# Graph and expert layers on one core: where GpSimd's adding scatters and bucket scatters stand, and how the last row tiles are ordered

## The diff under test

GpSimd's order in a row tile's turn was: gathers of the first group, bucket scatters of tile i-2, gathers of the second group, two adds together. It is now: gathers of the first group, one add, gathers of the second group, bucket scatters of tile i-1, one add. The sync queue waits for the loads of a pair of expert tiles in another order (both weights, then both token loads). The row loop ends two turns sooner on every engine; the last two row tiles are taken together, with expert tiles 36 and 37 between their steps, and what is left runs in the loop of the remaining tiles. GpSimd, not the sync queue, writes the padding. VectorE chooses the last tiles two at a time between the rows that it takes back. The wait for `rank_taken` in `products` takes the number given, and `logits` waits for it too. ScalarE's order changes in the same way and is left out here.

```diff
--- before.py
+++ after.py
@@ -51,6 +51,7 @@
     NQ = SLOTS // Q
     LEAD = 6
     EARLY = 2 * (NT + 1 - LEAD)
+    FIRST = EARLY - 4
     SURE = -(-2 * N // P)
     MT = (2 * N + E * (P - 1)) // P
     TRASH = NROW
@@ -232,21 +233,23 @@
             sp.wait_ge(pool_step, 6)
             sp.dma_start(out[TRASH:TRASH + P, :], pad[:, 0:D]).then_inc(trash_out, 16)
 
-            for i in range(NT + 1):
+            for i in range(NT - 1):
                 if i >= 1:
                     store(i - 1)
                 a, b = tiles_of(i + 1)
-                if a is not None and b < EARLY:
+                if a is not None:
                     weights(a)
+                    weights(b)
                     tokens(a)
                     tokens(b)
-                    weights(b)
-
-            sp.wait_ge(pads_ready, 2)
-            for e in range(E):
-                r = sp.value_load(pad_row[0:1, e:e + 1], min_val=0, max_val=PAD_AT - P)
-                sp.dma_start(buckets[ds(r, P), :], pad[:, :]).then_inc(pads_out, 16)
-            for a in range(EARLY, SURE):
+
+            store(NT - 2)
+            store(NT - 1)
+            weights(FIRST + 2)
+            weights(FIRST + 3)
+            tokens(FIRST + 2)
+            tokens(FIRST + 3)
+            for a in range(FIRST + 4, SURE):
                 weights(a)
                 tokens(a)
             for a in range(SURE, MT):
@@ -344,20 +347,26 @@
                     out=out, out_offset=bass.IndirectOffsetOnAxis(ap=y_idx[:, k:k + 1], axis=0),
                     in_=y[:, k * D:(k + 1) * D], in_offset=None, compute_op=ALU.add).then_inc(m_sum, 16)
 
-            for i in range(NT + 1):
-                if 2 * i < NG:
-                    gathers(2 * i)
-                if i >= 2:
-                    to_buckets(i - 2)
-                if 2 * i + 1 < NG:
-                    gathers(2 * i + 1)
-                a = tiles_of(i - 1)[0]
+            for i in range(NT - 1):
+                a, b = tiles_of(i - 1)
+                gathers(2 * i)
                 if a is not None:
-                    if a:
-                        add_rows(a - 1)
                     add_rows(a)
+                gathers(2 * i + 1)
+                if i >= 1:
+                    to_buckets(i - 1)
+                if b is not None:
+                    add_rows(b)
+            gathers(NG - 1)
+            add_rows(FIRST - 2)
+            to_buckets(NT - 2)
+            add_rows(FIRST - 1)
             to_buckets(NT - 1)
-            for a in range(EARLY - 3, SURE):
+            pool.wait_ge(pads_ready, 2)
+            for e in range(E):
+                r = pool.value_load(pad_row[0:1, e:e + 1], min_val=0, max_val=PAD_AT - P)
+                pool.dma_start(buckets[ds(r, P), :], pad[:, :]).then_inc(pads_out, 16)
+            for a in range(FIRST, SURE):
                 add_rows(a)
             pool.wait_ge(m_sum, 16 * SURE)
             for a in range(SURE, MT):
@@ -667,22 +676,19 @@
             for g in range(2):
                 for k in range(CG):
                     one_hot(g, k)
-            for i in range(NT + 1):
+            for i in range(NT - 1):
                 a = tiles_of(i)[0]
                 if i >= 1:
-                    zn_scale_of(i - 1, 2 * i + 2 if i < NT else NG)
+                    zn_scale_of(i - 1, 2 * i + 2)
                 else:
                     for k in range(CG):
                         one_hot(2, k)
-                if 2 * i < NG:
-                    add_group(2 * i)
+                add_group(2 * i)
                 if a:
                     rows_back(a - 1)
                 if i >= 1:
                     route(i - 1, 2 * i + 3)
                     places(i - 1)
-                    if i == NT:
-                        break
                     na, nb = tiles_of(i + 1)
                     if na is not None:
                         next_tile(na)
@@ -690,26 +696,36 @@
                 else:
                     for k in range(CG):
                         one_hot(3, k)
-                if 2 * i + 1 < NG:
-                    add_group(2 * i + 1)
+                add_group(2 * i + 1)
                 n = with_bias(i)
                 if a is not None:
                     rows_back(a)
                 x1_and_z(i, n)
 
+            zn_scale_of(NT - 2, NG)
+            n = with_bias(NT - 1)
+            add_group(NG - 1)
+            x1_and_z(NT - 1, n)
+            rows_back(FIRST - 1)
+            route(NT - 2, NG)
+            zn_scale_of(NT - 1, NG)
+            places(NT - 2)
+            next_tile(FIRST + 2)
+            next_tile(FIRST + 3)
+            route(NT - 1, NG)
+            rows_back(FIRST)
+            places(NT - 1)
             n = step(dve.tensor_tensor(pad_f[0:1, :], waiting[0:1, :], bucket_key[0:1, :], ALU.subtract))
             after(n)
             n = step(dve.tensor_tensor(pad_f[0:1, :], pad_f[0:1, :], bucket_at[0:1, :], ALU.add))
             after(n)
             dve.tensor_copy(pad_row[0:1, :], pad_f[0:1, :]).then_inc(pads_ready, 1)
-            for a in range(EARLY, EARLY + 3):
+            for a in range(EARLY, EARLY + 4):
                 next_tile(a)
-            rows_back(EARLY - 2)
-            rows_back(EARLY - 1)
-            for a in range(EARLY + 3, MT):
-                next_tile(a)
-            for a in range(EARLY, SURE):
+            for a in range(FIRST + 1, SURE):
                 rows_back(a)
+                for b in range(EARLY + 4 + 2 * (a - FIRST - 1), min(EARLY + 6 + 2 * (a - FIRST - 1), MT)):
+                    next_tile(b)
             for a in range(SURE, MT):
                 dve.wait_ge(tile_ready, a + 1)
                 with dve.If(dve.value_load(tile_used[0:1, a:a + 1], min_val=0, max_val=1)):
...
@@ -873,12 +898,12 @@
                                         xn_t[:, t % 2 * D + d * P:t % 2 * D + (d + 1) * P], ident[:, :])
                 last.then_inc(own_tr, 1)
 
-            def products(t):
+            def products(t, ranked):
                 pe.wait_ge(own_copied, t + 1)
                 pe.wait_ge(group_added, min(2 * t + 2, NG))
                 if t:
                     pe.wait_ge(x1_ready, t)
-                    pe.wait_ge(rank_taken, t)
+                    pe.wait_ge(rank_taken, ranked)
                 for d in range(KD):
                     pe.matmul(ps_x[:, 0, 0:D], own_t[:, d * P:(d + 1) * P], wown_sb[:, d * D:(d + 1) * D],
                               start=(d == 0), stop=False)
@@ -898,6 +923,7 @@
                 pe.wait_ge(z_copied, t + 1)
                 if t:
                     pe.wait_ge(masks_ready, t)
+                    pe.wait_ge(rank_taken, t)
                 for d in range(KD):
                     last = pe.matmul(ps_l, z_t[:, d * P:(d + 1) * P], wr_sb[:, d * E:(d + 1) * E],
                                      start=(d == 0), stop=(d == KD - 1))
@@ -951,10 +977,9 @@
                                      w2_sb[:, ds(e * (KH * D) + j * D, D)], start=(j == 0), stop=(j == KH - 1))
                 last.then_inc(m_o, 1)
 
-            for i in range(NT + 1):
+            for i in range(NT - 1):
                 a, b = tiles_of(i)
-                if 2 * i < NG:
-                    group(2 * i)
+                group(2 * i)
                 if a is not None:
                     rows_t(a)
                 if i >= 1:
@@ -966,19 +991,32 @@
                 if a is not None:
                     layer1(a)
                     rows_t(b)
-                if i < NT:
-                    own_transpose(i)
+                own_transpose(i)
                 if i >= 1:
                     ranks(i - 1)
-                if 2 * i + 1 < NG:
-                    group(2 * i + 1)
+                group(2 * i + 1)
                 if a is not None:
                     layer2(a)
-                if i < NT:
-                    products(i)
+                products(i, i)
                 if a is not None:
                     layer1(b)
-            for a in range(EARLY, SURE):
+            z_transpose(NT - 2)
+            own_transpose(NT - 1)
+            group(NG - 1)
+            products(NT - 1, NT - 2)
+            layer2(FIRST - 1)
+            pe.wait_ge(x1_ready, NT)
+            logits(NT - 2)
+            rows_t(FIRST)
+            layer1(FIRST)
+            ranks(NT - 2)
+            z_transpose(NT - 1)
+            layer2(FIRST)
+            logits(NT - 1)
+            rows_t(FIRST + 1)
+            ranks(NT - 1)
+            layer1(FIRST + 1)
+            for a in range(FIRST + 2, SURE):
                 rows_t(a)
                 layer2(a - 1)
                 layer1(a)
```

More of the change, by code:

```diff
@@ L809, in _ @@
                     scaled(b)
-                if i < NT:
-                    own_copy(i)
-                if i + 1 < NT:
-                    own_rows(i + 1)
+                own_copy(i)
+                own_rows(i + 1)
                 if i >= 1:
@@ L817, in _ @@
                     gelu(b)
-            for a in range(EARLY, SURE):
+            z_copy(NT - 2)
```

(11 more changed lines are left out.)

## The program it belongs to

```python
def _L0_gnn_ref(x, edge_src, edge_dst, adj_vals, w_nbr, w_own, bias):
    h = x @ w_nbr
    msgs = adj_vals[:, None] * h[edge_src]
    agg = jax.ops.segment_sum(msgs, edge_dst, num_segments=x.shape[0])
    return agg + x @ w_own + bias
...
def _L0_ffn_ref(x, Wr, br, ln_g, ln_b, W1, b1, W2, b2):
    logits = xt @ Wr + br
    probs = jax.nn.softmax(logits, axis=-1)
    top_p, top_idx = jax.lax.top_k(probs, TOP_K)          # TOP_K = 2
    weights = top_p / top_p.sum(axis=-1, keepdims=True)
    ...
    xe = xn[None, :, :] * ln_g[:, None, :] + ln_b[:, None, :]
    h = jax.nn.gelu(jnp.einsum('end,edh->enh', xe, W1) + b1[:, None, :], approximate=False)
    y = jnp.einsum('enh,ehd->end', h, W2) + b2[:, None, :]
    ...
x = x + _L0_gnn_ref(_layernorm(x, axis=-1), src, dst, edge_weight, ...)
x = x + _L0_ffn_ref(_layernorm(x, axis=-1)[None], ...)[0]
```

## Baseline

| what | value |
|---|---|
| median of 3 runs | 878.73 us |
| the profiled execution, its own time | 876.16 us |
| its span in the trace | 874.4 us |
| TensorE busy | 696.1 us, 80% of the span |
| GpSimd busy | 511.7 us, 59% |
| VectorE busy | 431.6 us, 49% |
| granted TensorE clock, mean | 0.92 of full speed |
| TensorE busy from 240 to 660 us | 375.5 of 420 us, clock 0.97 |
| TensorE busy from 740 to 780 us | 21.3 of 40 us, clock 0.78 |
| last gather issued | 690.42 us |

### One profiled run, no edit

The page is one execution under the profiler, slowest core; times in us unless marked ns, Lnnn a source line. Parts: engine busy times, 40 slices in busy tenths (PEclk is TensorE's granted clock), DMA queues, the critical chain, the costliest instruction groups (busy, mean ns, idle before and its releaser), DMA issues. The chain is left out here.

```text
span 874.4 us, 15177 instructions
## 1 busy us (share of the span) xinstructions
PE 696.1 (80%) x4670; PEld 645.8 (74%) x4670; DVE 431.6 (49%) x2240; ACT 226.3 (26%) x699; POOL 511.7 (59%) x521
## 2 busy tenths in 40 slices
PE   0167666789989888988898989888988878579983
PEld 0166656689979887987797978888978777469972
DVE  5426664556657455655573556455644553151110
ACT  4201101123312231223122322223222133124431
POOL 1477777777676667666766676667667522112211
PEclk9987777779999999999998999999999998689997
DMA  8984333566665656565655665665656544636641
GB/s 274 338 300 111 112 109 113 159 197 205 210 209 162 190 185 203 167 201 174 201 168 156 219 183 181 164 217 173 187 160 225 144 136 116 201 100 204 201 126 14
DMA packets 57778, 155.07 MB, mean 177 GB/s; under 512 B 10784, under 2 KB 35872, under 8 KB 50016
## 3 DMA queue, kind: packets, MB, share of 16 engines
q1 hardware_dynamic: 28992, 89.22, 29.7%
q0 software_dynamic: 28704, 64.83, 28.1%
HBM read 132.85 MB, written 21.16 MB: 176 GB/s over the span
## 5 line engine op out<-in xcount | busy, mean ns | idle before, releaser
L291 POOL DMA_INDIRECT G<-tab,idx x392 | 375.6, 958 | 145.6 <-issue 145.0
L862 PE MATMUL ps_agg<-S,G 128*128 128x128 f32 x1568 | 212.4, 298 | 42.4 <-DMA G<-tab,idx 42.4
L862 PEld LDWEIGHTS ps_agg<-S,G 128*128 128x128 f32 x1568 | 202.8, 211 | 47.0 <-DMA G<-tab,idx 46.7
L950 PE MATMUL ps_o<-w_sb,hid_t 128*128 x832 | 208.7, 408 | 11.4 <-DVE y L662 6.4
L795 ACT ACTIVATE hid_t<-ps_h,wx 128x128 f32<-128x128 f32 x416 | 119.0, 368 | 352.4 <-PE ps_h L934 352.4
L934 PE MATMUL ps_h<-xe_t,wx 128*128 128x128 f32 x1664 | 197.8, 278 | 2.8 <-issue 2.8
L934 PEld LDWEIGHTS ps_h<-xe_t,wx 128*128 128x128 f32 x1664 | 194.0, 193 | 5.0 <-issue 3.5
L950 PEld LDWEIGHTS ps_o<-w_sb,hid_t 128*128 128x128 f32 x832 | 167.1, 206 | 40.6 <-issue 16.6
L343 POOL DMA_INDIRECT out<-y,y_idx x52 | 83.2, 1600 | 167.4 <-DVE y L665 89.4
L662 DVE TENSOR_TENSOR y<-ps_o,wx 128x256 f32<-128x256 f32 x52 | 22.1, 425 | 237.0 <-PE ps_o L950 230.8
L495 DVE TENSOR_SCALAR S<-iota_f,rel,wgt_sb 128x128 f32<-128x128 f32 x392 | 127.5, 353 | 2.0 <-issue 2.0
(11 more groups left out here) (111 smaller groups left out, 484.8 us busy)
## 6 DMA issues: line engine op xcount, KB each, us to landing
wx<-W1x SPq DMA_DIRECT2D x52, 1158.0 KB, 6.1
w_sb<-W SPq DMA_DIRECT2D x8, 1024.0 KB, 14.9
xe<-buckets SPq DMA_DIRECT2D x52, 129.0 KB, 2.4
G<-tab,idx POOLq DMA_INDIRECT x392
xs<-x SPq DMA_DIRECT2D x5, 640.0 KB, 9.3
tab<-wx SPq DMA_DIRECT2D x5, 640.0 KB, 3.4
out<-xs SPq DMA_DIRECT2D x25, 128.0 KB
buckets<-pad SPq DMA_DIRECT2D x8, 129.0 KB, 2.6
```

Source lines behind the costliest of these rows:

```text
L291: pool.indirect_dma_start(out=to, out_offset=None, in_=tab, in_offset=bass.IndirectOffsetOnAxis(ap=at, axis=0)).then_inc(done, 16)
L862: last = pe.matmul(ps_agg[:, g % 2, d * P:(d + 1) * P], G[:, s * D + d * P:s * D + (d + 1) * P], S[:, s * P:(s + 1) * P], start=(k == 0 an ...
L950: last = pe.matmul(ps_o[:, 0, 0:D], hid_t[:, (k * KH + j) * P:(k * KH + j + 1) * P], w2_sb[:, ds(e * (KH * D) + j * D, D)], start=(j == 0) ...
```

## Timing with the edit

The kernel now needs 2.7% more time.

The kernel after took 901.14 us, the median of 4 runs (898.82 to 904.31); the kernel before, timed beside it, 878.05 us. The ratio is 1.0272, with a 95% interval of 1.0228 to 1.0315: slower by some 23 us. The profiled execution took 898.82 us, with a span of 896.9 us against 874.4.

What follows compares the result with a forecast made beforehand. GpSimd was taken to set the pace mid-kernel, its wait for places closing a loop. From 878.7 us, +28 (some 17 row tiles), +6 (first six) and -27 (tail) gave 886 us, range 850 to 900.

Steps and rivals of the forecast that it cites:

- The period of the loop: Row loop: GpSimd's wait for places closes a 30.9 us loop; period +1.6 us, +28 us in some 17 row tiles.
- The adds set apart: GpSimd, row loop: separating the two adding scatters removes the second one's idle 3.07 us per row tile.
- the strongest way to the other side: Row loop: places come early enough that GpSimd never waits; period 26.5 us, 806 us; faster by over 0.2% had chance 0.31.
- The first row tiles: Start of the row loop: the first six row tiles, without expert tiles, cost +1 us each, +6 us.
- The tail: End of the kernel: TensorE's waits of 12.07, 6.45, 5.9 us and some 7 us of slow matmuls nearly vanish, net -27 us.
- new stalls: In the tail, about 5 us come back as stalls in the new order, already counted in the -27 us.

## Looking back

### Why the prediction was right in its direction, and where its sizes failed

**The main cause of the slowdown is a wait that closes a loop.** The change puts GpSimd's bucket scatters of a row tile ahead of the gathers that TensorE needs next. The scatters need the row tile's places, which TensorE and VectorE work out only in the same turn. So GpSimd stands still, 63.2 us in 14 waits from 240 to 660 us, and the gathers behind it come late: TensorE waited 55.2 us for them in the same stretch, where in the kernel before it waited 8.1 us for gathers and 32.5 us for bucket loads. With GpSimd's row loop alone put back, all else of the change kept, the kernel took 853.3 us against 875.6 before and 901.1 after. With the bucket scatters alone put back it took 852.3 us, so with the adds still apart it is the place of the bucket scatters that costs the time.

**The period of the loop: right.** The prediction summed the steps from the places over the bucket scatters, one add, the gathers and TensorE's matmuls back to the next places, and forecast 1.6 us more for each row tile. Over 16 row tiles the period went from 29.45 to 31.07 us, 1.6 us more. The parts agree too. From the first bucket scatter to the last gather behind it the forecast had 13.4 us, and the kernel after took 13.6 us (565.72 to 579.32). From there back to the next bucket scatter the forecast had 18.7 us, or some 17.5 us if TensorE is not slowed after its waits, and measured are 17.6 us (to 596.94). That the lower of the two came true was partly luck: `layer2`, which took 5.00 us behind the old wait for the bucket load (551.66 us in the kernel before), took 3.62 us (554.36 in the kernel after), but TensorE was slowed behind its new waits for the gathers, where the groups at 547.33 and 579.28 took 6.76 and 6.21 us and the one at 562.63 only 3.82. When one add of 1.9 us was swapped to the other side of the bucket scatters, with the same work, the period fell to 29.72 us and 23 us came back, as a loop through GpSimd's wait foretells; 0.5 us of the 1.9 us per turn stayed unexplained.

**The adds set apart: the gap between them vanished, the gain did not come.** In the kernel before, GpSimd stood idle 3.07 us ahead of the second add, which waits for the first to land. The prediction took this as a gain that the loop would eat up, and it did. As the strongest way to the other side it named 806 us, if GpSimd never waited for the places. The runs show that this needs one thing more: with the bucket scatters late again and the adds apart the kernel took 852.3 us, since the second add then waited 2.6 to 3.8 us for an expert tile that was too new; with each add one tile older it took 817.4 us, at a period of 26.75 us.

**The first row tiles: the term that was mis-sized.** The prediction put the first six, those without expert tiles, at +1 us each, +6 us, with no working, and every later one at the loop's 1.6 us. Measured from the last gather of group 2 to that of group 16, the kernel after lost 19.8 us, some 12 us more than the 7.6 us forecast, and this is most of what was missing. Four of the turns, from group 4 to group 12, came as forecast, at 0.9 us more each. The other three did not, as the loop was costed only in its steady state, and two things stand before that. The first bucket scatters come one turn sooner, and GpSimd waited 3.44 us for the first places, as this timeline of GpSimd, kernel after, 60 to 90 us, shows:

```profile
70.07 0.99 POOL L294 DMA_INDIRECT G<-tab,idx  x1 [0.30 <-issue]
74.50 0.99 POOL L334 DMA_INDIRECT buckets<-zrow,place_i  x1 [3.44 <-DVE place_i L641]
75.80 0.98 POOL L334 DMA_INDIRECT buckets<-zrow,place_i  x1 [0.30 <-issue]
77.08 1.00 POOL L294 DMA_INDIRECT G<-tab,idx  x1 [0.30 <-issue]
```

That wait and the two scatters, 2.6 us, make 6 us, and the turn from group 2 to group 4 grew by 5.8 us. And where the expert tiles come in, the kernel before had gathers in store: its turns to groups 14 and 16 took 22.8 and 24.9 us on GpSimd, and TensorE took both groups without waiting, group 14 at 200.59, 6.2 us after its last gather had been issued. In the kernel after these two turns took 26.8 and 31.3 us, 10.5 us more: GpSimd waited 4.29 and 4.76 us for the places, and TensorE then 2.75 and 3.91 us for the gathers. Here the lines of the first of the two turns, TensorE before, then GpSimd and TensorE after:

```profile
200.59 3.74 PE L862 MATMUL ps_agg<-S,G 128*128 128x128 f32 x32
```

```profile
196.32 0.99 POOL L334 DMA_INDIRECT buckets<-zrow,place_i  x1 [4.29 <-DVE place_i L641]
```

```profile
208.74 5.45 PE L887 MATMUL ps_agg<-S,G 128*128 128x128 f32 x32 [2.75 <-DMA G<-tab,idx]
```

No run changed the start of the loop alone, so this splitting is read from the two traces and not shown by an experiment.

**The tail: right in kind, 4 us too large.** The prediction gave it 27 us, for the padding writes of the sync queue, the run of ten tile choices on VectorE and the slow matmuls behind both. Measured are 23.3 us in the trace, and 22.3 us in time with GpSimd's loop put back. The prediction let about 5 us come back as new stalls; TensorE's waits of over 0.4 us from the last gather to 780 us sum to 10.2 us, and the longest of them, 4.38 us, hangs on a chain. GpSimd waited 19.20 us for the places of the last but one row tile, issued its scatters by 759.64, and these had landed only at 767.77, when the sync queue could read the bucket back. That this chain is where the missing 4 us went is likely and not shown by a run. Timeline of the kernel after, 756 to 773 us:

```profile
758.33 1.00 POOL L334 DMA_INDIRECT buckets<-zrow,place_i  x1 [19.20 <-DVE place_i L641]
759.64 0.96 POOL L334 DMA_INDIRECT buckets<-zrow,place_i  x1 [0.30 <-issue]
...
767.77 1.51 SPq L228 DMA_DIRECT2D xe<-buckets  x2
768.39 0.97 POOL L334 DMA_INDIRECT buckets<-zrow,place_i  x1 [5.88 <-DMA buckets<-zrow,place_i]
...
771.78 0.58 PE L947 MATMUL ps_t<-ident,xe 128*128 128x128 f32 x2 [4.38 <-DMA xe<-buckets]
```

So the forecast of 886 us came out 15 us low, and 901 us lies just above its range of 850 to 900: 12 us from the first turns, 4 us from the tail, next to nothing from the loop's period.

### What to carry to other kernels

An engine that issues in order is a place where unrelated chains meet: before a step is moved forward in its queue, follow what that step waits for, and add up the loop from there over what then stands behind it; if the sum exceeds the period, the move slows the kernel, even where it removes idle time elsewhere on that engine. When work is interleaved to fill a gap, check how old its data are: one tile older was worth 35 us here. And cost a loop's start as well as its steady turn, since a queue that must wait each turn can no longer build up a store of finished work.

### What the runs showed of the hardware

In the stretches read, the gathers landed later in the new order. In the kernel before, a half group (four gathers) whose last gather was issued at 543.01 was ready at 546.38, 3.4 us later; in the kernel after the half group issued up to 574.22 was ready only at 579.28, 5.1 us later, and the one issued up to 541.21 at 547.33, 6.1 us later. Windows of the kernel after (length, busy time and instructions of each engine, granted clock, DMA share, GB/s):

```profile
547.00:551.00 4.00, 3.67 (x17) 3.67 (x18) 0.00 (x0) 0.00 (x0) 3.08 (x4) 0.50 0.55 110
...
554.00:563.00 9.00, 9.00 (x68) 8.59 (x67) 4.19 (x24) 4.16 (x13) 4.03 (x5) 1.00 0.27 82
...
575.00:579.00 4.00, 0.21 (x2) 0.01 (x1) 3.83 (x19) 1.14 (x4) 3.08 (x4) 0.80 1.03 384
```

In the last of these the DMA engines were full, at 384 GB/s, with two weight loads of 1158 KB each as a likely cause: the kernel after issues them back to back from 567.23, ahead of these gathers, and the kernel before one at a time. No run took them away, so what they add to the loop stays open. The Trainium skill, in "DMA: Bandwidth & Descriptors" (section "Anatomy of one DMA — SWDGE (gpsimd) path"), gives a transfer of this path about 2.0 us plus its bytes divided by 436e3, an estimated 2.3 us for a gather of 128 KB. The median of the gathers of the kernel after, from issue to landing, was 3.0 us, so the measurement is longer and decides.

The first line shows what a wait of 4.80 us costs TensorE beyond itself: the granted clock was 0.50, the lower level of 1.2 GHz, and the group took 6.76 us where the next one, behind 9 us of full work at 1.00, took 3.82 us. In the fastest kernel, with the bucket scatters late and each add one tile older, where TensorE's longest wait for a bucket load was 2.1 us, the mean granted clock from 240 to 660 us was 0.99, against 0.94 in the kernel after.
